# Two linear-attention layers on one core: earlier output-weight bounds, reordered second unit, split last transposes

**Profiler page.** How to read it: one execution, slowest core, us unless ns; L and a number is a source line. 1 busy time by engine, 2 the same in 40 slices (tenths; PEclk the granted TensorE clock), 3 DMA queues, 4 the chain that set the end, 5 groups by cost and what they waited for, 6 DMA issues and landing times.

```text
span 782.0 us, 18082 instructions
## 1 busy us (share of the span) xinstructions
PE 755.1 (97%) x6967; PEld 405.4 (52%) x6967; DVE 691.5 (88%) x1413; ACT 517.3 (66%) x1012; POOL 440.9 (56%) x434
## 2 busy tenths in 40 slices
PE   5999979999999999999999999999999999999997
PEld 3456345564554546546464554645464464646443
DVE  7889979789898999999988898898888899888986
ACT  5886857657667686885866685665757476471553
POOL 2363594674647757487673755447264545637343
PEclk9999989999999999999999999999999999999999
DMA  9969695976939769595785939688584948669282
GB/s 328 327 128 240 180 192 176 163 186 142 187 113 178 201 132 201 132 193 164 137 192 127 206 93 185 157 162 204 92 206 105 190 139 171 140 118 180 55 162 82
DMA packets 291367, 130.29 MB, mean 167 GB/s; under 512 B 261712, under 2 KB 262096, under 8 KB 291280
## 3 DMA queue, kind: packets, MB, share of 16 engines
q1 hardware_dynamic: 288544, 124.74, 71.8%
q10 hardware_dynamic: 2736, 4.39, 1.6%
HBM read 47.22 MB, written 16.88 MB: 82 GB/s over the span
## 4 chain that ended last, share of the span: by engine, by line
PE 63%; DVE 22%; issue 6%; ACT 6%; DMA 2%; POOL 1%; SPq 1%; DVEq 0%; ACTq 0%; POOLq 0%
PE ring L545 49%; PE ring L600 3%; DVE sb_k_or_qt L1096 3%; PE att_ps L715 2%; DVE ring L1191 2%; DVE sb_y_stats L1195 2%; PE ring L614 2%; DVE sb_ht_parts L1211 2%; ACT sb_k_or_qt L1501 2%; DMA sb_k_or_qt<-sb_tanh 2%; PE ring L767 1%; DVE sb_ht_parts L1223 1%; DVE sb_row_peak L929 1%; PE ring L619 1%; ACT sb_v_or_q L1561 1%
## 5 line engine op out<-in xcount | busy, mean ns | idle before, releaser
L545 PE MATMUL ring<-sb_w_hi,sb_xt_parts 128*128 128x512 f16 x1024 | 309.0, 379 | 0.6 <-DVE sb_cols L996 0.6
L545 PE MATMUL ring<-sb_w_lo,sb_xt_parts 128*128 128x512 f16 x512 | 194.0, 379 | 0.0
L545 PEld LDWEIGHTS ring<-sb_w_hi,sb_xt_parts 128*128 128x128 f16 x1024 | 100.4, 98 | 123.8 <-issue 4.2
L545 PE MATMUL ring<-sb_w_hi,sb_ht_parts 128*128 128x512 f16 x512 | 156.1, 380 | 2.2 <-issue 1.7
L1785 POOL TENSOR_TENSOR sb_htok<-sb_ht_parts,sb_htok 128x512 f16<-128x512 f32 x60 | 75.1, 1273 | 123.3 <-ACT sb_htok L1538 123.3
L1801 POOL TENSOR_TENSOR sb_tanh<-sb_v_or_q,sb_kq_hi 128x512 f16<-128x512 f32 x64 | 74.0, 1157 | 82.3 <-ACT sb_kq_hi L1583 81.4
L545 PE MATMUL ring<-sb_w_lo,sb_ht_parts 128*128 128x512 f16 x256 | 97.0, 379 | 0.0
L545 PEld LDWEIGHTS ring<-sb_w_hi,sb_ht_parts 128*128 128x128 f16 x512 | 50.1, 98 | 62.9 <-issue 2.9
L1576 ACT ACTIVATE sb_v_or_q<-ring,sb_ln_one 128x512 f32<-128x512 f32 x64 | 43.8, 685 | 57.0 <-DVE ring L1137 56.8
L545 PEld LDWEIGHTS ring<-sb_w_lo,sb_xt_parts 128*128 128x128 f16 x512 | 50.1, 98 | 59.2 <-issue 0.3
L1776 POOL TENSOR_TENSOR sb_x<-sb_x,sb_bias_o 128x512 f32<-128x512 f32 x64 | 79.3, 1275 | 0.0
(11 more groups left out here) (251 smaller groups left out, 1563.9 us busy)
## 6 DMA issues: line engine op xcount, KB each, us to landing
out<-sb_x SPq DMA_DIRECT2D x14, 1024.0 KB, 5.7
sb_x<-out SPq DMA_DIRECT2D x8, 1024.0 KB, 5.4
sb_rows_now<-film_rows SPq DMA_DIRECT2D x15, 512.0 KB, 4.5
sb_x<-in_x SPq DMA_DIRECT2D x7, 1024.0 KB, 5.5
sb_mask_add<-mask_terms SPq DMA_DIRECT2D x15, 256.0 KB, 5.8
sb_w_hi<-in_L_cond_W_emb SPq DMA_DIRECT2D x1, 1536.0 KB, 14.4
sb_w_lo<-in_L_cond_W_emb SPq DMA_DIRECT2D x1, 1536.0 KB, 14.5
sb_w_hi<-in_L_cond_film_emb_W ACTq DMA_DIRECT2D x1, 1536.0 KB, 11.3
```

The lines of the kernel that those rows point to most:

```text
L545: last = nc.tensor.matmul(out, lhs, rhs, start=(n == 0), stop=(n == len(pairs) - 1))
```

**Timings so far.**

| what | value |
|---|---|
| median of 3 runs | 782.73 us (782.72 to 783.75) |
| time of the profiled execution | 783.78 us |
| span of the profile | 782.0 us |
| PE busy | 755.1 us (97%) |
| VectorE busy | 691.5 us (88%) |
| ScalarE busy | 517.3 us (66%) |
| GpSimd busy | 440.9 us (56%) |
| PE busy from 160 to 740 us | 576.48 of 580 us |
| PE busy from 90 to 105 us | 8.25 of 15 us, mean granted clock 0.80 |
| PE busy from 760 us to the end | 17.02 of 22.1 us |

**Reference program.**

```python
def layer(x, emb, mask, h, ...):
    xn = ln(x)
    q = softmax over the features of a head (xn @ Wq + bq)
    k = softmax over the tokens (xn @ Wk + bk, masked)
    v = (xn @ Wv + bv) * mask
    att = einsum('bnhd,bnhl->bhdl', k, v)
    y = einsum('bnhd,bhdl->bnhl', q, att)
    scale, shift = split(silu(emb) @ W_emb + b_emb)
    h = ln(y) * (1 + scale) + shift
    return x + silu(h) @ W_out + b_out
```

**Patch.**

- The peak of the first output weight is found between the values of tiles 2 and 3 of unit 0. Its matmul with ones stands before unit 0's second product, and its scales are made between the two pairs of unit 0's y. Before, the peak came after both pairs and the scales after two masked keys of unit 1.
- All four query sums of unit 0 come after the masking of the attention matrix, where two came before it.
- The bias of the values has a semaphore of its own, and its bound is found ahead of the scale of the query weight; `fold(0, K_)` comes ahead of the first masked key.
- ScalarE makes the sums, and one tile's squares, of x(2) between the values of unit 0 and its attention matrix.
- In unit 1, ScalarE makes the high values of tile 0 ahead of the last two high parts of h, and GpSimd makes the low values of tile 0 between two pairs of h.
- The last unit's transposed queries come in two halves of two tiles for the high and the low part each.
- In the last unit GpSimd adds the epsilon to the variance of tiles 1 to 3, and two of its final additions wait for more of the last unit's z.

The diff, shortened to its core:

```diff
@@ -445,6 +446,13 @@
                 sp.wait_ge(kt_lo_ready, 16 * (u + 1))
+                if u == LAST:
+                    half = 2 * D
+                    turn(blocks_of(qt_hi)[:, 0:8], kq_hi[:, 0:half], q_hi_ready, 4 * u + 2, qt_hi_ready)
+                    turn(blocks_of(qt_lo)[:, 0:8], q_lo[:, 0:half], q_lo_ready, 4 * u + 2, qt_lo_ready)
+                    turn(blocks_of(qt_hi)[:, 8:16], kq_hi[:, half:2 * half], q_hi_ready, 4 * u + 4, late_qt_hi)
+                    turn(blocks_of(qt_lo)[:, 8:16], q_lo[:, half:2 * half], q_lo_ready, 4 * u + 4, late_qt_lo)
+                    return
                 turn(blocks_of(qt_hi), kq_hi[:], q_hi_ready, 4 * (u + 1), qt_hi_ready)
...
@@ -504,7 +512,8 @@
             load_x(1)
-            for dst, src in zip((bias_v, bias_q[0], bias_o[0]), bias_d[0]):
+            load_row(bias_v[:], bias_d[0][0], v_bias_loaded)
+            for dst, src in zip((bias_q[0], bias_o[0]), bias_d[0][1:]):
                 load_row(dst[:], src, row_bias_loaded[0])
...
@@ -755,6 +764,8 @@
                     take_bank("Y", pair[0], u)
+                    if u == LAST and pair[0] == 2:
+                        pe.wait_ge(late_qt_hi, 16)
                     if u == 0 and pair[0] == 2:
...
@@ -768,6 +779,8 @@
                         pe.wait_ge(qt_lo_ready, 16 * (u + 1))
+                    elif u == LAST:
+                        pe.wait_ge(late_qt_lo, 16)
                     for t in pair:
...
@@ -794,6 +807,7 @@
                 first_rows()
+                sum_w(0, O_)
                 attend(0)
...
@@ -820,11 +834,7 @@
                     pe.wait_ge(w_ready[1], 2)
-                if u == 1:
-                    project_tokens("V", u, V_, xt_hi, xt_lo, (0,), at=((6, lambda: sum_w(0, O_)),))
-                    project_tokens("V", u, V_, xt_hi, xt_lo, (1, 2, 3))
-                else:
-                    project_tokens("V", u, V_, xt_hi, xt_lo)
+                project_tokens("V", u, V_, xt_hi, xt_lo)
                 if u == B:
...
@@ -1200,6 +1210,8 @@
                 dve.wait_ge(y_mv_ready, 4 * u + hi)
+                if u == LAST and lo:
+                    return
                 nc.vector.tensor_scalar(y_var[:, lo:hi], y_mean_var[:, lo:hi, 1], EPS, None, ALU.add).then_inc(y_var_ready, 1)
...
@@ -1232,6 +1244,8 @@
                         centre(u, t)
+                    if pair[0] == 0:
+                        between()
 
...
@@ -1258,18 +1272,18 @@
                                                ).then_inc(emb_ready, 1)
+                dve.wait_ge(v_bias_loaded, 16)
+                link(nc.vector.tensor_reduce(v_bound[:, 0:1], bias_v[:], AX_X, ALU.max, apply_absolute_value=True))
                 find_scale(0, Q_)
                 find_peak(0, V_)
+                fold(0, K_)
                 masked_keys(0, 0)
                 masked_keys(0, 1)
-                fold(0, K_)
                 masked_keys(0, 2)
                 fold(0, Q_)
-                dve.wait_ge(row_bias_loaded[0], 48)
-                link(nc.vector.tensor_reduce(v_bound[:, 0:1], bias_v[:], AX_X, ALU.max, apply_absolute_value=True))
                 find_scale(0, V_)
...
@@ -1285,22 +1299,24 @@
                 values(0, 2)
+                find_peak(0, O_)
                 values(0, 3)
                 last_value_low()
-                query_sums(0, (0, 1))
                 dve.wait_ge(blocks_loaded, 16)
                 mask_attention(0)
-                query_sums(0, (2, 3))
+                query_sums(0)
                 query_recip(0)
-                attended_all(0)
-                find_peak(0, O_)
+
+                def scales_of_output():
+                    find_scale(0, O_)
+                    output_scale(0)
+
+                attended_all(0, scales_of_output)
 
                 masked_keys(1, 1)
-                find_scale(0, O_)
-                output_scale(0)
                 affine(0, 0)
...
@@ -1462,19 +1478,19 @@
 
-            def x_sums(unit):
+            def x_sums(unit, tiles=range(T)):
                 act.wait_ge(x_loaded[unit % XR], 16 * (unit // XR + (unit % XR > 0)))
                     act.wait_ge(xp_lo_ready, 4)
-                for t in range(T):
+                for t in tiles:
                     nc.scalar.activation(unused(unit)[:, t, :], xt(unit, t), ACT.Identity, accum_out=x_sum[:, t:t + 1]).then_inc(x_summed, 1)
 
-            def x_squares(unit):
+            def x_squares(unit, tiles=range(T)):
 
                 act.wait_ge(x_summed, 4 * unit)
-                for t in range(T):
+                for t in tiles:
                     nc.scalar.activation(unused(unit)[:, t, :], xt(unit, t), ACT.Square, bias=x_minus[:, t:t + 1],
...
@@ -1605,6 +1621,8 @@
                 tanh_of(u - 1, 3)
+                if u == 1:
+                    high_values(1, (0,))
                 high_h(u - 1, 2)
...
@@ -1638,12 +1656,17 @@
                 high_queries(0, 3)
-                high_values(0, (1, 2))
+                high_values(0, (1,))
+                x_sums(2, (0,))
+                high_values(0, (2,))
+                x_sums(2, (1,))
                 last_value_high()
+                x_sums(2, (2, 3))
+                x_squares(2, (0,))
                 high_attention(0)
+                x_squares(2, (1,))
                 copy_first_rows()
-                x_sums(2)
-                x_squares(2)
+                x_squares(2, (2, 3))
                 load_film_w(1, 0)
...
@@ -1770,17 +1793,17 @@
                 layer = layer_of(u)
-                pool.wait_ge(row_bias_loaded[layer], (48, 32)[layer])
+                pool.wait_ge(row_bias_loaded[layer], 32)
                 pool.wait_ge(xh_ready, 4 * (u + 1))
 
-            def low_h(unit):
+            def low_h(unit, tiles=range(T)):
                 if unit:
                     pool.wait_ge(xp_lo_ready, 4)
-                for t in range(T):
+                for t in tiles:
                     pool.wait_ge(h_hi_ready, 4 * unit + t + 1)
...
@@ -1825,8 +1848,8 @@
                 low_values(0, (0, 1, 2))
+                x_mean(2)
                 low_attention(0)
-                x_mean(2)
                 x_norm(2)
...
@@ -1838,9 +1861,15 @@
                     low_weight(0, O_, o0_ready)
-                low_h(u - 1)
-                if layer_of(u) == 0:
-                    low_values(u)
+                if u == 1:
+                    low_h(0, (0, 1))
+                    low_values(1, (0,))
+                    low_h(0, (2, 3))
+                    low_values(1, (1, 2, 3))
+                else:
+                    low_h(u - 1)
+                    if layer_of(u) == 0:
+                        low_values(u)
                 low_queries(u)
...
@@ -1873,6 +1902,9 @@
             def last_power(t):
+                if t:
+                    pool.wait_ge(y_mv_ready, 4 * LAST + t + 1)
+                    nc.gpsimd.tensor_scalar(y_var[:, t:t + 1], y_mean_var[:, t, 1:2], EPS, None, ALU.add).then_inc(y_var_ready, 1)
                 pool.wait_ge(y_var_ready, 2 * LAST + t + 1)
...
@@ -1888,10 +1920,12 @@
             last_unit(LAST)
-            for t in range(T):
+            for t in range(T - 1):
                 last_power(t)
-
+            pool.wait_ge(z_ready, 4 * LAST + 3)
             add_output(LAST - 1, 2, 0)
+            last_power(3)
+            pool.wait_ge(z_ready, 4 * UNITS)
             add_output(LAST - 1, 3, 1)
```

More of the change, by code:

```diff
@@ L317, in build @@
         v_full = sem("v_full")
-        last_v_low = sem("last_v_low")
+        last_v_low, v_bias_loaded = sem("last_v_low"), sem("v_bias_loaded")
+        late_qt_hi, late_qt_lo = sem("late_qt_hi"), sem("late_qt_lo")
         turn_allowed = sem("turn_allowed")
@@ L987, in fold @@
                 else:
-                    dve.wait_ge(row_bias_loaded[layer], (48, 32)[layer])
+                    dve.wait_ge(row_bias_loaded[layer], 32)
                     bias, shift = (bias_q[layer] if m == Q_ else bias_v)[:], shift_at(layer, m)
@@ L1224, in gate, with attended_all @@
                                                op0=ALU.add, op1=ALU.mult).then_inc(h_ready, 1)
-            def attended_all(u):
+            def attended_all(u, between=lambda: None):
                 for pair in ((0, 1), (2, 3)):
@@ L1655, in step @@
                 h_beside_keys(u)
-                high_values(u, range(T))
+                high_values(u, range(int(u == 1), T))
                 if prepares is not None:
```

**Effect.** New time over old: 0.9962, so close to no change.

The changed kernel took 780.51 us (median of 8, 779.58 to 781.35) against 782.9 us for the kernel before on the same chip (median of 8, 782.72 to 783.75). The ratio is 0.9962, with a 95% interval of 0.9953 to 0.9971: about 3.0 us less, as 0.0038 x 782.9; the two medians differ by 2.4 us. The profiled execution took 781.35 us with a span of 779.5 us, so it is the slowest of the 8. The profile of the kernel before is of an execution of 783.78 us, 0.9 us above its median.

What follows compares the result with a forecast made beforehand. TensorE, busy 576.48 of 580 us in the middle, left only the two ends to gain: 3.2 us at the start plus 1.5 us at the end, 4.7 us, a little less with new waits. Forecast 778.4 us, between 776.0 and 780.7.

Steps and rivals of the forecast that it cites:

- new waits: At the start, where the output then waits for h's transposes: a little less than the summed gain of 4.7 us.
- The peak, 2.20 us, moves to where VectorE idles 1.42 us: Start, VectorE: the output weight's peak leaves the serial path for an idle wait for a product; its scales stay on it.
- VectorE wins an estimated 1.7 us on the way to h: Start: the peak moves into idle time and two query sums, about 0.9 us, fall behind the attention matrix; 1.7 us won.
- GpSimd's low values end about 3 us earlier, and the wait of 6.8 us shrinks to near 3: Ahead of unit 1's attention: low values about 3 us earlier; TensorE's wait shrinks, also because TensorE arrives almost 1 us later.
- The start is worth 3.2 us: Start of the span: 3.2 us gained, less something where the output then waits for h's transposes.
- The 1.3 us counted for ScalarE's early high value: Unit 1: ScalarE's first high value moves into its 2.49 us idle time before h's last high parts, about 1.3 us more.
- A shorter wait gives back up to 1 us of clock: Unit 1's attention, 2.77 us after the long wait against 1.66 us in unit 0: up to 1 us may come back.
- The value bias may not have landed when VectorE asks for it: Rival: output weight or value bias lands late, stalling unit 0, about 784 us; chance within 0.2% 0.05, slower 0.02.
- Held-up y makes TensorE almost 1 us later: Ahead of unit 1's attention: later y holds TensorE, which arrives almost 1 us later and so waits less.
- The end is worth 1.5 us: Last unit: earlier query halves remove about 1.2 us, VectorE's operations and last affine some 0.4 us; counted as 1.5 us.

**Why the prediction was right in its range and direction, and wrong in the size of the start.**

The main cause of the measured gain is twofold. At the start, VectorE's peak of the first output weight left the serial path to unit 0's h: with the peak, its scales and two query sums put back alone, unit 0's output started at 105.68 instead of 103.79 us, and the kernel's ratio to the one before was 1.0017 instead of 0.9962. (In that profile the output starts 0.24 us later than in the kernel before, 105.68 against 105.44 us, and half clock lies over 3.8 us of its dense matmuls, which costs 1.9 us more; so that kernel falls behind even the one before.) At the end, the last unit became 1.6 us shorter: from the last attention to the last residual it is 26.10 us instead of 27.70 us before, and 27.75 us, with a ratio of 0.9983, in the changed kernel with the last unit as it was before. So of the 3.0 us by the ratio about 1.6 us come from the end and 1.3 us from the start; each is known to about 1 us from the times. The forecast went from 782.7 to 778.4 us, 4.3 us less: 3.2 us for the start and 1.5 us for the end, less a little for new waits. The measured 780.51 us lies only 0.2 us inside the slow edge of its range, 776.0 to 780.7 us.

- **The peak, 2.20 us, moves to where VectorE idles 1.42 us.** Right. It ran from 56.51 us beside unit 0's last value product. The value behind it came at 59.09 instead of 57.35 us, but unit 0's attention started only 0.67 us later, and that is the bias below: in two profiles with the peak in its new place and an earlier bias it started at 59.91 and 59.99 us, against 60.00 us before, and at 59.96 us with the peak in its old place and the bias as early.
- **VectorE wins an estimated 1.7 us on the way to h.** The figure came out at 1.83 us (its last parts of h began at 92.33 instead of 94.16 us), but by luck: the late bias had cost unit 0 0.67 us, and the stretch behind unit 0's attention was 2.5 us shorter. Among others, the first affine of h took 0.99 instead of 1.61 us, which was not counted.
- **GpSimd's low values end about 3 us earlier, and the wait of 6.8 us shrinks to near 3.** Right: the attention started 3.00 us earlier, after a wait of 2.39 us.
- **The start is worth 3.2 us.** This is the step that failed. It counted what was won ahead of the attention, and took what the output might wait for as a small remainder. That remainder was the rule. Already in the kernel before, h's transposes landed near 104.6 us, 0.8 us ahead of the output's start at 105.44 us, so the attention alone could bring the output forward by 0.8 us. In the changed kernel the output waited 2.41 us for the transposes, which landed at 103.5 us, 1.1 us earlier than before: their sources came 1.74 us earlier (GpSimd's last low part of h ended at 96.09 us, before at 97.83), but the second transpose took 5.3 instead of 4.7 us to land. So the output started 1.65 us earlier, not 3. The 1.3 us counted for ScalarE's early high value were worth nothing: with that alternation undone the attention started 1.15 us later and the output at 103.52 us, no later than with it.
- **A shorter wait gives back up to 1 us of clock.** Wrong in the profiled execution. The attention ran at full clock, 1.71 us, but the granted clock was 0.50 (1.2 GHz) from about 105.0 to 108.2 us, after two waits of TensorE of 2.39 and 2.41 us. There it lay over dense matmuls and cost 1.6 us, half of 3.2, so that unit 2's attention started only 0.13 us earlier than before. With both waits filled with unused products the clock stayed at 1.00 and unit 2's attention started 1.63 us earlier than before. Where the fall lands differs between executions: in two profiles with the same order at the start and no filling it did not come at all, and the lead was 2.16 and 2.53 us. With the alternation undone, or the bias asked for late, it lay over the attention (2.77 and 2.73 us), and the lead was 2.00 and 2.63 us. The Trainium skill, "TensorE: Matmul & The Clock Gate", section "Part 1: The HAM clock gate", says of the first matmuls of a kernel that the same kernel shows different numbers of slow ones from run to run. Carried over to this fall, the gain at the start has no single size; the traces here agree.
- **The value bias may not have landed when VectorE asks for it.** This was the rival to a gain. It happened, at a smaller price: in the changed kernel's profile the bias landed at 20.5 us after VectorE had idled 1.21 us, and with the bound at its old place unit 0's output started 0.82 us earlier. In other profiles with the early bound the bias landed at 19.7 to 20.7 us and VectorE lost 0.2 to 1.15 us, so the price differs between executions. The output weight, the other half of that rival, was there in time.
- **Held-up y makes TensorE almost 1 us later.** Right in kind, larger in size: TensorE reached the wait for the values at 97.28 instead of 95.92 us, 1.36 us later, of which unit 0's later start is 0.67 us. Its waits for y's centring grew from 0.7 to 1.8 us. The wait for the values then absorbed this.
- **The end is worth 1.5 us.** Right: 1.6 us. The halves removed the waits of 0.35 and 0.93 us; with them alone in one piece again the stretch to the last residual was 1.09 us longer. The other 0.56 us are VectorE's three small operations and the last affine together; how they share it was not measured. The last affine took 0.74 instead of 1.17 us, and with GpSimd's additions let loose again 1.18 us. It reads two inputs from SBUF, and the Trainium skill, "GPSIMD Engine Reference", section "1. Specifications", names contention on the shared SBUF interfaces for such VectorE instructions; the runs agree.

What stays open: with the gaps filled the time stayed at 781.16 us although the start was 1.50 us ahead of the changed kernel's profile. Its trace shows 2.1 us of waits for transposed low queries against 0.7 us; why these came was not tried. What decides where the half clock falls, and why the bias lands up to 1 us earlier in some executions, stays open too.

**What to carry to other kernels.**

When a long wait is shortened, look at what the next instruction behind it waits for: a gain ahead of the attention is cut to the gain of the transposes that the output needs, and work that only advances the other operand is worth nothing. The trace of the kernel before shows the limit: the transposes landed 0.8 us before they were used. A load that an in-order engine asks for earlier must have its landing time checked against the moment of asking: an idle slot of 1.0 us became a stall of 0.4 to 1.4 us plus 0.7 us of work on the path. Two short waits of TensorE in place of a long one can move the half clock from idle time onto dense matmuls, so compare the granted clock of the same stretch in several executions before a gain is sized.

**What the runs showed of the hardware that was not expected.**

The half clock is not tied to one place. In four profiles (before, alternation undone, bias bound late, peak put back) it began between 98.9 and 100.3 us, in or just behind the first of TensorE's waits in unit 1, and lay over the attention (2.7 to 2.8 us for 96 matmuls instead of 1.71). In the changed kernel's own profile it began at 105.0 us, and in two profiles with the same start it never came. In the kernel with the peak put back the executions split by mean clock into two groups about 2 us apart.

Half a transpose does not land in half the time: the whole low part of the last queries took 5.8 us from issue to landing with the queries in one piece, the halves 4.1 us in the median. What the halves bring is that the first can be sent before the last queries are made: the first high half was issued 4.2 us ahead of the last attention, the whole high part 1.5 us ahead.

The second transpose of h landed 4.7 and 4.8 us after its issue in the two profiles where GpSimd makes the four low parts of h one after another, and 5.3 to 5.5 us in the six where a low part of the values stands between them. The cause stays open.
